# Moving the last latent pair, the router's picks and the latent output product, and reordering GpSimd's work, in a two-layer attention, feed-forward and expert kernel

### Which function is being tuned?

```python
x = L0_attn_x                                  # (8, 512, 256)
xn = layernorm(x)
s = retention(xn, ...)                         # 4 heads, chunks of 64
g = silu(local_ffn(xn, ...))                   # 2 layers: windowed attention over 2 x 2048, gated GELU feed-forward
x = x + s * g
xn = layernorm(x)
# latent attention, 16 heads in 8 pairs
c_q, c_kv = xn @ W_DQ, xn @ W_DKV
Q = concat(c_q @ W_UQ, rope(c_q @ W_QR)); K = concat(c_kv @ W_UK, rope(xn @ W_KR)); V = c_kv @ W_UV
scores = where(causal, clip(Q @ K.T, -80, 80), -inf)
s = (softmax(scores / sqrt(24)) @ V) @ W_O
# experts: top 2 of 8
probs = softmax(xn @ gate_w); topw, topi = top_k(probs, 2); topw /= topw.sum()
out = sum over the chosen experts of topw * (gelu(xn @ w1[e]) @ w2[e])
return x + s * silu(out)
```

### What was edited?

It does four things. On GpSimd, in the u loop, the reciprocal roots, the retention norms and the query sums come ahead of the scaling of the local probabilities. The last latent pair (pair 7) has its scores after the t loop and in chunk 0, where they were inside tile 3; its values, the ranks, the transposes by token and of the attention output follow in chunks 3, 3, 4 and 5, where they were in 1, 2, 2 and 3. The router's picks on VectorE come after the first gate_up, where they came before it. The latent output product is done at steps 3 and 4, where it was at 2 and 3. Two buffers move with it: the transposed attention output lies in curT, and two hidden chunks in PT_even.

```diff
 # buffers
-        hT = [pairs_space[:, at:at + T] for at in [2 * slot + c * T for c in range(3)] + [0, T, 2 * T]]
+        hT = ([pairs_space[:, 2 * slot + c * T:2 * slot + (c + 1) * T] for c in range(3)]
+              + [PT_even[:, 0:T], PT_even[:, T:2 * T], pairs_space[:, 2 * T:3 * T]])
-        rrot = [hT[4], hT[5]]
+        rrot = [pairs_space[:, T:2 * T], pairs_space[:, 2 * T:3 * T]]
-        attnT = sq[:, 1, :].rearrange("p (c n) -> p c n", c=DC)
+        attnT = curT[:, :, 1:T + 1]
...
 # TensorE
                 for t in range(NT):
-                    if s.behind:
+                    if s.behind and t < 3:
                         latent_scores(b - 1, 4 + t, (0, 1))
...
+                    if s.ahead:
+                        v_product(k + 1, t)
                     if s.behind and t == 3:
                         latent_values(b - 1, 2)
-                    if s.ahead:
-                        v_product(k + 1, t)
...
-                    if s.behind and t == 3:
-                        latent_scores(b - 1, 4 + t, (2,))
+                if s.behind:
+                    latent_scores(b - 1, PAIRS - 1, (0, 1))
...
-                    if s.behind and c == 1:
+                    if s.behind and c == 0:
+                        latent_scores(b - 1, PAIRS - 1, (2,))
+                    if s.behind and c == 3:
                         latent_values(b - 1, 3)
...
-                    if s.behind and c == 2:
+                    if s.behind and c == 3:
+                        ranks(b - 1)
+                    if s.behind and c == 4:
                         by_token(b - 1, 3)
-                        ranks(b - 1)
-                    if s.behind and c == 3:
+                    if s.behind and c == 5:
                         pe.wait_ge(outD, doneD["aTM", b - 1, 3])
                         for i in range(2):
                             pair_transposes("attnT", b - 1, i, lambda t, c: attn[:, t, c * P:(c + 1) * P])
...
-                    if s.behind and u in (2, 3):
-                        latent_output(b - 1, u - 2)
+                    if s.behind and u in (3, 4):
+                        latent_output(b - 1, u - 3)
...
 # ScalarE
             def stream_in(b, i):
                 ps = takeA("curT", b, i)
+                if i == 0 and b - B - 3 >= 0:
+                    act.wait_ge(mmD, DJ["lo", b - B - 3, 1] + 1)
...
             def attn_in(b, i):
                 ps = takeA("attnT", b, i)
-                if i == 0 and b + 2 < B:
-                    act.wait_ge(ssq_rdy, NT * (B + b + 3))
...
-                if s.behind:
-                    latent_exp(b - 1, PAIRS - 1)
                 for c in range(NHC):
                     if s.here:
                         gelu(k, c)
                     if s.ahead and c == 0:
                         heads_in(k + 1, 1)
-                    if s.behind and c == 1:
+                    if s.behind and c == 0:
+                        latent_exp(b - 1, PAIRS - 1)
+                    if s.behind and c == 3:
                         values_out(b - 1, 3)
...
 # GpSimd (causal of the last pair follows the t loop)
                 for u in range(2 * NT + 3):
+                    if s.ret and u in (4, 6, 8):
+                        ret_norms(k, u // 2 - 2)
+                    if s.ret and k + 2 < B and u == 6:
+                        reciprocal_roots(var_1, rstd_1, k + 2)
+                    if s.lat and u == 2:
+                        reciprocal_roots(var_x, rstd_x, b)
+                    if s.lat and u in (5, 6, 8):
+                        query_sum(b, (u - 4) // 2)
                     if s.ahead and u < 2 * NT:
                         scale_probabilities(k + 1, u)
-                    if s.ret and u in (4, 6, 8):
-                        ret_norms(k, u // 2 - 2)
-                    if s.ret and k + 2 < B and u == 7:
-                        reciprocal_roots(var_1, rstd_1, k + 2)
...
-                    if s.lat and u == 2:
-                        reciprocal_roots(var_x, rstd_x, b)
-                    if s.lat and u in (5, 6, 8):
-                        query_sum(b, (u - 4) // 2)
...
 # VectorE
-                    if s.behind and t == 3:
-                        clipped(b - 1, 4 + t, (0, 1))
...
                 if s.behind:
+                    clipped(b - 1, PAIRS - 1, (0, 1))
                     by_token(b - 1, 2)
...
-                if s.behind:
-                    router_probabilities(b - 1)
-                    router_pick(b - 1, 0)
-                    router_pick(b - 1, 1)
-                    router_weights(b - 1)
...
                     if s.here:
                         gate_up(k, c)
+                    if s.behind and c == 0:
+                        clipped(b - 1, PAIRS - 1, (2,))
                     if s.ahead and c == 0:
                         scale_qk(k + 1, 3)
+                    if s.behind and c == 0:
+                        router_probabilities(b - 1)
+                        router_pick(b - 1, 0)
+                        router_pick(b - 1, 1)
+                        router_weights(b - 1)
...
-                    if s.behind and c == 2:
-                        by_token(b - 1, 3)
+                    if s.behind and c == 3:
                         router_ranks(b - 1)
                         router_rows(b - 1)
                         row_ends(b - 1, 0)
+                    if s.behind and c == 4:
+                        by_token(b - 1, 3)
...
-                    if s.behind and u in (2, 3):
-                        latent_out(b - 1, u - 2)
                     if s.lat and u == 2:
                         gated_sum(b, 2)
                         gated_sum(b, 3)
                         ln_variances(var_x)
                     if s.lat and u == 3:
                         tokens_apply(b)
+                    if s.behind and u in (3, 4):
+                        latent_out(b - 1, u - 3)
```

More of the change, by code:

```diff
@@ L107, in ring_a_jobs @@
                 j += [("roT", k - 1, 3)]
+            if s.ahead:
+                j += [("v", k + 1, t)]
             if s.behind and t == 3:
                 j += [("av", b - 1, 2)]
-            if s.ahead:
-                j += [("v", k + 1, t)]
             if s.ret:
@@ L174, in ring_d_jobs @@
         if s.behind:
-            j += [("aTM", b - 1, 2)]
+            j += [("sc", b - 1, 7, 0), ("sc", b - 1, 7, 1), ("aTM", b - 1, 2)]
         for c in range(NHC):
@@ L178, in ring_d_jobs @@
                 j += [("a", k, c)]
-            if s.behind and c == 2:
-                j += [("aTM", b - 1, 3), ("rank", b - 1)]
+            if s.behind and c == 0:
+                j += [("sc", b - 1, 7, 2)]
+            if s.behind and c == 3:
+                j += [("rank", b - 1)]
+            if s.behind and c == 4:
+                j += [("aTM", b - 1, 3)]
         for u in range(2 * NT + 3):
@@ L195, in ring_d_jobs @@
                 j += [("rout", k, 0)]
-            if s.behind and u in (2, 3):
-                j += [("lo", b - 1, u - 2)]
+            if s.behind and u in (3, 4):
+                j += [("lo", b - 1, u - 3)]
             if s.lat and u == 4:
@@ L1048, in _ @@
                         ret_turned("roT", k - 1, 3)
+                    if s.ahead:
+                        v_copy(k + 1, t)
                     if s.behind and t == 3:
                         values_out(b - 1, 2)
-                    if s.ahead:
-                        v_copy(k + 1, t)
                     if s.ret:
@@ L1216, in _ @@
                 if s.behind:
+                    causal(b - 1, PAIRS - 1)
                     scatter_rows(b - 1, 0)
```

### What does the profiler show before the change?

The page is one execution under the profiler, slowest core; times in us unless marked ns, Lnnn a source line. Parts: engine busy times, 40 slices in busy tenths (PEclk is TensorE's granted clock), DMA queues, the critical chain, the costliest instruction groups (busy, mean ns, idle before and its releaser), DMA issues. The chain is left out here.

```text
span 3192.8 us, 42318 instructions
## 1 busy us (share of the span) xinstructions
PE 2830.2 (89%) x15646; PEld 1892.9 (59%) x15646; DVE 1594.8 (50%) x3890; ACT 1182.2 (37%) x2240; POOL 1067.1 (33%) x769
## 2 busy tenths in 40 slices
PE   6999999999999998998989898989888669999990
PEld 4565655656566565555554545455544358889990
DVE  6656656565565646475757575656555410000002
ACT  4444453444435344343434444434432212222221
POOL 5424334232433424353535353525331301111112
PEclk8999999999999999899989998999978679999995
DMA  3000000000000011000000001010101069898875
GB/s 128 10 24 26 25 14 24 21 17 24 27 28 38 24 42 57 4 28 23 27 21 24 27 9 42 4 47 4 40 4 40 20 256 345 330 352 324 327 289 161
DMA packets 86055, 261.73 MB, mean 82 GB/s; under 512 B 10941, under 2 KB 50189, under 8 KB 67165
## 3 DMA queue, kind: packets, MB, share of 16 engines
q1 hardware_dynamic: 79372, 241.26, 20.8%
q0 software_dynamic: 6480, 17.77, 1.5%
HBM read 210.69 MB, written 44.12 MB: 80 GB/s over the span
## 5 line engine op out<-in xcount | busy, mean ns | idle before, releaser
L1168 POOL TENSOR_TENSOR s_qk<-s_qk,s_rrec 128x1024 f32<-128x1024 f32 (+1 forms) x128 | 215.2, 1681 | 719.8 <-DVE s_rrec L1321 719.7
L959 ACT ACTIVATE s_qk<-s_qk,s_mx 128x256 f32<-128x256 f32 (+1 forms) x512 | 239.9, 470 | 398.8 <-DVE s_mx L1315 398.8
L551 PE MATMUL s_pA<-s_w_wqkv,s_curT 128*128 128x512 f32 x768 | 367.8, 618 | 5.6 <-ACT s_curT L935 3.7
L1917 DVE COPY m_xT<-m_px 128x256 f32<-128x256 f32 x71 | 30.1, 424 | 479.1 <-PE m_px L1836 479.1
L1847 PEld LDWEIGHTS m_ph<-m_xT,m_w 128*128 128x128 f32 x2272 | 266.1, 193 | 5.4 <-issue 1.8
L1847 PE MATMUL m_ph<-m_xT,m_w 128*128 128x128 f32 x2272 | 266.7, 276 | 1.2 <-DVE m_xT L1917 1.2
L1861 PE MATMUL m_py<-m_w,m_hT 128*128 128x256 f32 x1136 | 258.5, 381 | 0.0
L694 PE MATMUL s_pD<-s_mixer 32*128 32x512 f32 (+3 forms) x1024 | 205.9, 521 | 53.7 <-DVE s_pairs L1410 38.5
L551 PEld LDWEIGHTS s_pA<-s_w_wqkv,s_curT 128*128 128x128 f32 x768 | 145.7, 197 | 179.4 <-issue 166.7
L1410 DVE TENSOR_SCALAR s_pairs<-s_pD 128x1024 f32<-128x1024 f32 (+1 forms) x192 | 193.8, 1038 | 103.9 <-PE s_pD L694 71.9
L1781 POOL DMA_INDIRECT acc_s<-m_y,m_goal x71 | 68.1, 959 | 482.3 <-ACT m_y L1880 482.3
(11 more groups left out here) (220 smaller groups left out, 5006.9 us busy)
## 6 DMA issues: line engine op xcount, KB each, us to landing
m_w<-in_m_w SPq DMA_DIRECT2D x142, 1024.0 KB, 5.6
m_xin<-rows_s SPq DMA_DIRECT2D x71, 129.0 KB
m_acc<-acc_s SPq DMA_DIRECT2D x16, 512.0 KB, 5.1
s_cur<-in_x SPq DMA_DIRECT2D x8, 512.0 KB, 3.4
xn_s<-s_cur SPq DMA_DIRECT2D x8, 512.0 KB, 2.6
s_s_tm<-xn_s SPq DMA_DIRECT2D x8, 512.0 KB, 3.2
cur_s<-s_cur SPq DMA_DIRECT2D x8, 512.0 KB, 2.6
s_s<-s_s_tm SPq DMA_DIRECT2D x8, 512.0 KB, 2.6
```

Source lines behind the costliest of these rows:

```text
L551: last = nc.tensor.matmul(out, lhs(c), rhs(c), start=(c == 0), stop=(c == n - 1))
L959: last = nc.scalar.activation(pi, pi, ACT.Exp, scale=-1.0, bias=mx[:, u, i:i + 1], accum_out=rsum[:, u, i:i + 1])
L1168: nc.gpsimd.tensor_tensor(pi, pi, rrec[:, u, :].unsqueeze(2).broadcast_to((P, 4, 256 - lo)), ALU.mult).then_inc(p_rdy, 1)
```

### What were the times without the change?

| what | value |
| --- | --- |
| median of three runs | 3197.83 us |
| the profiled execution's own time, and its span | 3194.56 us, 3192.8 us |
| PE busy over the span | 2830.2 us (89%) |
| DVE, ACT, POOL busy | 50%, 37%, 33% |
| stage from 1687 to 1854 us (latent work): span, PE busy, granted clock | 167 us, 150.38 us, 0.95 |
| the same stage: transposes of the latent attention's output (s_mixer, L562) start | 1745.20 us |
| the same stage: first result of the down projection is added (L1361) | 1761.83 us |
| load of 512 KB into s_s_tm, from issue to landing (median of 8) | 3.2 us |

### What happened to the run time?

Run time went down by 2.7%.

The changed kernel takes 3108.86 us (median of four runs, 3105.8 to 3109.27) against 3195.98 us for the kernel before, measured with it. The ratio is 0.9726 with a 95% interval of 0.971 to 0.9743, a gain of 87 us. The forecast was 3159 us with a range of 3135 to 3185.

What follows compares the result with a forecast made beforehand. PE was taken to bound the stages touched. About 6.5 us in each of seven stages made 45 us, less a quarter 34, plus 5 for the first eight stages 39: so 3159 us, range 3135 to 3185.

Steps and rivals of the forecast that it cites:

- only what shortens PE's idle time counts: Latent stages: PE, busy 150.4 of 167 us, bounds them and no arithmetic is removed, so only shorter PE idle time gains.
- three waits in each of seven stages: Three PE idle stretches of a latent stage (2.20, 1.96 and 1.71 us), to give about 6.5 us a stage, 45 us.
- The query sum behind a scaling: Latent stage: the query sum behind a scaling costs 1.71 us of PE idle time; 1.5 us expected back a stage.
- Roots first and the output product later: Before the token transposes: layer norm waits 2.10 us for GpSimd's roots; roots first, two output products into holes, about 3 us.
- Pair 7 behind the value product: Tile 3: pair 7's scores wait 2.20 us for banks VectorE must read; moved, PE has other work, most expected back.
- A quarter off for waits that reappear: Seven latent stages: a quarter off the 45 us for waits reappearing behind the next chain, leaving 34 us.
- The first eight stages, 5 us: They only get GpSimd's new order; of PE's 22.2 us of waits on its scaling over the run, perhaps 5 go.
- The risk of the late load of x: Gated sums: loads of x and scatters 4 to 6 us late would take the gain back, leaving about 3205 us.

### Why was the prediction right about the direction and wrong about the size?

The main cause of the 87 us is TensorE's clock. In the six full latent stages PE's busy time fell from 929 to 877 us for the same matmuls, and its idle time only from 93 to 81 us, with the granted clock at 0.97 in place of 0.92 of 2.4 GHz. So 52 of the 64 us that these stages gained were shorter matmuls. Short waits had been followed by stretches at 1.2 GHz, and the change removes one of them outright, TensorE's wait for the query sum on GpSimd: removed alone, it gave 22 of the 52 us.

**The step that failed.** The prediction said that only what shortens PE's idle time counts. It added up what three waits in each of seven stages would give back by their lengths; less a quarter, and with 5 us for the first eight stages, that came to 39 us. It left out what a wait does to the matmuls behind it. The kernel before showed it: in one stage a 1.70 us wait for the query sum was followed by about 10 us in which twelve latent scores took 3.66 us and not 1.99. The prediction had read another stage, in which the same wait was followed by full speed, and took it for all seven, though the stages lasted 166 to 173 us at clocks of 0.89 to 0.95. Even the stage that it read had half clock behind another wait: twelve projection matmuls took 7.62 us there, and 5.42 us after the change. That it was the clock and not the order is shown by unused matmuls put into the waits of the kernel before, with its order kept: about 8.9 us of added work a stage made the kernel 33 us faster (3160.6 against 3194.1 us). The six full stages became 37 us shorter, at a clock of 0.97 for 0.92. How much of the other 15 us of shorter matmuls shortened the kernel as well was not measured by itself. The Trainium skill, in "TensorE: Matmul & The Clock Gate", section "A second HAM failure mode: psum-queue depth-cycling", tells of a kernel in which frequent small idle times between groups of matmuls made the clock swing between half and full speed, while the median matmul ran at full speed. The trace agrees on the swing, with waits of 0.6 to 2.8 us and stage clocks of 0.89 to 0.95.

**The query sum behind a scaling, 1.5 us a stage: the most under-sized term.** Moving the query sums alone brought 41 us (3150.6 against 3192.0 us). In the six full stages that was 16.6 us of idle time, 2.8 a stage, and 22.0 us of shorter matmuls. The sum had 10.5 us for it, seven times 1.5. The wait did stand in seven stages, but in k = 8 to 14 and not, as assumed, in k = 9 to 15: the stage of k = 15 has no local attention, whose scaling the query sum had to wait for.

**Roots first and the output product later, 3 us a stage: the mechanism was right for the roots.** The layer norm started 4.7 us after its variances and now starts 1.9 us after them, and TensorE's wait of 1.96 us ahead of the token transposes is gone in the stage read after the change. GpSimd's whole new order alone, roots and query sums, brought 66 us (3130.3 against 3196.2 us), 25 more than the query sums alone. The output product's move alone brought 5 us (ratio 0.9982, 0.997 to 0.9994); the wait for the query sum was still followed by half clock in all six full stages. Together that is about 30 us where the sum had 21, again more than the waits' own lengths.

**Pair 7 behind the value product, 2 us a stage: wrong in its mechanism, and the size right by luck.** The 2.20 us wait did not go but became two, of 1.51 and 2.63 us, because VectorE reads pair 7 only after other work. Yet pair 7, ranks and router together are worth about 15 us on top of the rest (72 us faster without their move, 87 with it), where the sum had 14. That is luck, for the idle time that was to shrink grew. In the six full stages they add 8.9 us of idle time and take 20.4 us off the time in which TensorE is busy. In the kernel before the 2.20 us wait had half clock behind it in all six of these stages, the longer waits after the change in three of six. Why that is so is open: in one stage after the change the 2.64 us wait was followed by transposes at half speed (1.91 us for eight), in the next by full speed (1.04).

**A quarter off for waits that reappear.** Some did (the two waits around tile 3), but the runs above gave more than the waits' lengths and not less, so the deduction of 11 us went the wrong way.

**The first eight stages, 5 us: right, in mechanism and size.** They gained 4.4 us, and TensorE's waits there for GpSimd's scaling fell from 10.9 to 6.5 us.

**The risk of the late load of x: right to price, and it did not happen.** The gated sum, which needs it, starts as soon as the down projection's result is added, with no wait for the load.

**Which part was needed.** With GpSimd's order put back and all else changed the kernel was 10 us faster than before (3184.4 against 3194.1 us). So that order brings 66 us alone and about 75 with the rest, and the rest brings 10 us without it and about 20 with it.

### What carries over to other kernels?

Where PE is near 90% busy and the granted clock of a stage is below 1, price a short wait by its length and by the half clock behind it, and compare the same matmul before and after the wait in several stages, not in one. A cheap operation that another engine waits for belongs ahead of a longer one whose input comes later; here the order of two operations on an engine that was one third busy was worth 41 us. To learn what the clock costs, put unused matmuls, no longer than the waits, into the waits: if the kernel gets faster, it was the clock.

### What did the runs show of the hardware that was not expected?

- Waits of 1.4 to 2.8 us, alone or several close together, with matmuls before and behind them, were followed by 3 to 14 us at 1.2 GHz in some stages and by none in others of the same program. The wait of 1.7 us for the query sum had half clock behind it in four of six stages. After the change two stages in a row of 157 us ran at a clock of 1.00 with waits of 1.4 to 2.6 us in them.
- The granted clock and the length of single matmuls agree: eight 64x256 scores took 1.13 us at full and 2.08 us at half clock.
- A float32 matmul of 128x512 shows as two instructions and took 0.9 us at full clock (2.74 us for three), one of 128x256 0.46 us (2.32 us for five). Fillers sized at half of that turned a test of the clock into a slower kernel.
